# Two attention layers and a routed feed-forward on eight cores: query halves of sequence 1 four ticks later, its values ahead of them, two expert loads behind all stacking transfers, no zeros behind the first values

## The chip, the cores and the metric

One Trainium2 chip, all 8 cores, one launch. Each core works on 2 of the 16 sequences, so the cores run the same program on different data and exchange nothing. The metric is the device time of the slowest core in microseconds (us); lower is better.

## The reference, cut to what matters

```python
h   = mha(ln(x), ln(x), ln(x), W1..., causal=True)      # 16 heads of 16, 256 rows, width 256
x   = x + mha(h, ctx, ctx, W2..., causal=False)          # second layer: queries h, keys and values ctx
xn  = ln(x)
s   = xn @ W_gate + b_gate                               # 8 experts, the two best are kept
y   = sum_e w[e] * (relu(xn @ W1[e] + b1[e]) @ W2[e] + b2[e])
out = x + y
```

Everything is float32. The kernel gets that from TensorE by splitting each operand of a projection into a high part (a rounding copy) and a low part (the difference to it), and adds three products: high by high, high by low, low by high.

## The kernel before, in words

The two sequences of a core and the two layers give four units: unit 0 and 1 are sequence 0 and 1 in the causal layer, unit 2 and 3 the same in the second layer. A unit has 16 heads, taken as two halves of eight, so there are eight half units m = 0 to 7. Every head gets scores twice: once as queries by keys into `s_bank` (line 973), from which VectorE takes the row maxima (lines 641, 644; in the second layer 637), and once transposed with the maxima subtracted into `t_bank` (line 986), from which ScalarE takes the exponentials (line 500). GpSimd masks the causal ones (line 472), and TensorE multiplies groups of four heads by the values (line 1007).

**Ticks.** Each engine's program walks over the same numbered ticks, and tables say what stands at which tick: `S_START` and `T_START` place the eight heads of a half unit (scores of half unit 0 at ticks 0 to 7, of 1 at 9 to 16, of unit 1 from 17; transposed ones from ticks 13, 22, 30, ...), `VALUES_AT` the value groups (group 3 at tick 30), `JOBS_AT` everything else on TensorE, `SPLITS_AT` and `LOADS_AT` the weights. A tick is only a place in the order: an engine goes on when what it waits for is there. So each engine is a queue written out by hand. A job of `LATE` is read out of its bank one tick later.

**Jobs named below.** `k1`, `q1`, `v1` project keys, queries and values of the causal layer (two halves per sequence for `k1` and `q1`: numbers 0 and 1 are sequence 0, numbers 2 and 3 sequence 1), `k2`, `q2`, `v2` those of the second layer. `xt` is a transpose, `fold` and `foldb` join two weights, `mt` m transposes the maxima of half unit m (line 953); ScalarE copies them to `mrow` (line 541) and issues a small DMA from its own queue that puts them beside the queries (line 507), and the transposed scores of half unit m wait for it.

**Stacking.** Projected keys and queries are first written to staging tiles: high part by ScalarE (line 578), low part by VectorE (line 734). SyncE (SP) then issues SBUF to SBUF DMAs: 6 per unit for keys (`fill_keys`, line 346), 4 or 8 for queries (`fill_queries`, line 362; in the causal layer both halves of a sequence go together as four pairs of 256 KB, once the second half has been read). The staging place of the queries is single, so ScalarE writes the queries of sequence 1 only after all four transfers of sequence 0 have landed (`queries_stacked` in `evacuate`). VectorE takes the low part in its own order, behind the row maximum of the same tick.

**Weights.** Load j brings weights 2j and 2j + 1 (512 KB); 3 to 10 are the expert pairs up and down 0 to 7. Split n is ScalarE's high copy (line 489) at the tick of `SPLITS_AT` and the low part a tick later, by GpSimd (line 465) for n in `POOL_SPLITS`, else by VectorE (line 607). Weights 6 and 7 come with load 3, 8 and 9 with load 4, and so on. Two raw places (`sums`, `raw_own`) are used in turn, so load j waits for the splits of load j - 2.

**Zeros.** `keep_warm` (line 800) multiplies zeros on TensorE into a bank that nobody reads at that time.

## Time and profile before

| | us |
|---|---|
| median of 3 runs | 167.29 (166.99 to 167.94) |
| the profiled execution | 167.84 |
| its slowest core (core 4), first to last instruction | 166.1 |
| its other cores | 161.0 to 165.1 |
| busy on core 4: TensorE, VectorE, ScalarE, GpSimd | 152.1, 103.9, 92.7, 75.0 |

The spans of the cores differ by 5 us although the program is the same. The rows further down are of core 4 unless a group says otherwise; PE is TensorE, DVE VectorE, ACT ScalarE, POOL GpSimd, and a q behind the name means that the engine's sequencer issues a DMA.

### The profile page before, as it was taken

Reading aid. Unit: us, or ns where it says so; the run is one execution under the profiler, and the core shown is the slowest. Engines: PE = TensorE matmul, PEld = TensorE weight load, DVE = VectorE, ACT = ScalarE, POOL = GpSimd, SP = SyncE. Lnnn points to the kernel's source line nnn. Section 1 sums busy time; section 2 is a strip of 40 time slices with the busy share of each in tenths; the row PEclk is TensorE's granted clock in tenths of the full one; section 3 lists DMA queues with packets and bytes.
Section 4 is the critical chain, followed back from the end, with each engine's and each line's share of the span. In section 5 each row is a group of like instructions: output and inputs, shape, how many; then the busy total and the mean of one; then the engine's idle time right before and its main releaser. Section 6 shows DMA issues by size and latency. Waiting matters only on the chain.

```text
span 166.1 us, 3449 instructions; the slowest of 8 cores (161.0 to 166.1 us)
## 1 busy us (share of the span) xinstructions
PE 152.1 (92%) x1235; PEld 131.0 (79%) x1235; DVE 103.9 (63%) x323; ACT 92.7 (56%) x184; POOL 75.0 (45%) x89
## 2 busy tenths in 40 slices
PE   6999998488879999995999999999999999999991
PEld 5878887366658788854977677697999999999991
DVE  1368353999799937994569795412955855652443
ACT  3046161736867989542869675878443354635430
POOL 8748963795997965511300000114361514453410
PEclk9999999999999999998699999999999999999999
DMA  4998897587263636695271000000000000100001
GB/s 118 255 290 243 220 210 243 133 204 181 91 142 124 190 128 146 135 296 128 43 167 48 2 0 6 2 4 0 0 0 4 0 2 4 63 0 0 4 0 63
DMA packets 15708, 16.15 MB, mean 97 GB/s; under 512 B 1515, under 2 KB 14539, under 8 KB 15691
## 3 DMA queue, kind: packets, MB, share of 16 engines
q1 hardware_dynamic: 15611, 15.86, 36.1%
q8 instruction: 10, 0.16, 0.5%
q14 instruction: 7, 0.06, 0.1%
q10 hardware_dynamic: 80, 0.07, 0.1%
HBM read 7.98 MB, written 0.52 MB: 51 GB/s over the span
## 4 chain that ended last, share of the span: by engine, by line
PE 73%; DMA 10%; DVE 6%; SPq 4%; ACT 3%; issue 1%; ACTq 0%; POOL 0%; DVEq 0%; POOLq 0%
PE g_bank L810 21%; PE s_bank L810 11%; PE t_bank L986 8%; PE o_bank L1007 8%; PE s_bank L973 8%; PE o_bank L800 7%; DMA stack_q<-staging_q 4%; PE g_bank L818 4%; DMA raw_own<-in_w 3%; DMA stack_q<-mrow 3%; SPq L346 2%; PE g_bank L928 2%; SPq L362 2%; PE g_bank L934 1%; DVE s_bank L644 1%
## 5 line engine op out<-in xcount | busy, mean ns | idle before, releaser
L500 ACT ACTIVATE prob<-t_bank 128x384 f32<-128x384 f32 (+1 forms) x64 | 32.8, 543 | 10.7 <-PE t_bank L986 9.2
L973 PE MATMUL s_bank<-stack_k,stack_q 128*128 128x256 f32 x128 | 29.4, 314 | 5.5 <-DVE mx L644 4.5
L973 PEld LDWEIGHTS s_bank<-stack_k,stack_q 128*128 128x128 f32 x128 | 19.7, 193 | 11.8 <-issue 7.6
L986 PE MATMUL t_bank<-stack_q,stack_k 128*128 128x256 f32 x128 | 26.4, 296 | 2.5 <-DMA stack_q<-mrow 1.9
L986 PEld LDWEIGHTS t_bank<-stack_q,stack_k 128*128 128x128 f32 x128 | 19.6, 193 | 4.9 <-DMA stack_q<-mrow 2.3
L477 POOL TENSOR_TENSOR staging_q<-raw_own,staging_q 128x512 fp32r<-128x512 f32 x10 | 13.0, 1296 | 22.8 <-ACT staging_q L561 22.7
L637 DVE TENSOR_REDUCE mx<-s_bank 128x2 f32<-128x512 f32 x32 | 20.7, 685 | 2.3 <-PE s_bank L973 1.9
L810 PE MATMUL g_bank<-act_t,w_up 128*128 128x256 f32 x132 | 17.6, 283 | 0.0
L810 PEld LDWEIGHTS g_bank<-act_t,w_up 128*128 128x128 f32 x132 | 16.3, 188 | 0.7 <-issue 0.4
L406 POOL TENSOR_TENSOR rstd<-rstd,cst 128x2 f32<-128x2 f32 x4 | 3.1, 774 | 28.3 <-DVE rstd L619 27.3
L800 PE MATMUL o_bank<-staging_q 128*128 128x512 f32 x47 | 14.6, 454 | 1.4 <-POOL staging_q L410 1.4
L1007 PE MATMUL o_bank<-prob,val 128*32 128x256 f32 (+1 forms) x256 | 15.4, 358 | 0.0
L472 POOL TENSOR_SCALAR_AFFINE_SELECT prob<-prob 128x256 f32<-128x256 f32 x32 | 13.8, 448 | 3.7 <-ACT prob L500 3.3
L644 DVE CUSTOM_DVE_ANT_0 s_bank<-s_bank,cst 128x256 f32<-128x256 f32 x32 | 14.8, 463 | 0.0
L727 DVE SCALAR_TENSOR_TENSOR sums<-g_bank,wexp,sums 128x256 f32<-128x256 f32 x20 | 8.8, 479 | 8.0 <-PE g_bank L810 7.8
L800 PEld LDWEIGHTS o_bank<-staging_q 128*128 128x128 f32 x47 | 10.2, 224 | 3.5 <-POOL staging_q L410 1.4
L810 PE MATMUL g_bank<-w_down,staging_q 128*128 128x256 f32 x84 | 11.2, 282 | 0.0
L477 POOL TENSOR_TENSOR o_t<-x_in,o_t 128x512 fp32r<-128x512 f32 x5 | 6.4, 1287 | 10.2 <-ACT o_t L561 10.2
L1007 PEld LDWEIGHTS o_bank<-prob,val 128*32 128x32 f32 x256 | 6.7, 109 | 4.9
L641 DVE CUSTOM_DVE_ANT_0 s_bank<-s_bank,cst 128x128 f32<-128x128 f32 x32 | 9.7, 303 | 1.3 <-PE s_bank L973 1.0
L556 ACT ACTIVATE raw_own<-g_bank,bias 128x256 f32<-128x256 f32 x14 | 5.9, 471 | 8.3 <-PE g_bank L810 8.3
L818 PE MATMUL g_bank<-act_t,w_att 128*128 128x256 f32 x72 | 10.3, 287 | 0.1
(146 smaller groups left out, 290.7 us busy)
## 6 DMA issues: line engine op xcount, KB each, us to landing
stack_k<-w_down SPq DMA_DIRECT2D x24, 128.0 KB, 3.0
stack_q<-staging_q SPq DMA_DIRECT2D x8, 256.0 KB, 4.7
sums<-in_w SPq DMA_DIRECT2D x4, 512.0 KB, 5.3
raw_own<-in_w SPq DMA_DIRECT2D x4, 512.0 KB, 4.6
stack_q<-staging_q SPq DMA_DIRECT2D x16, 128.0 KB, 2.7
prob<-in_watt SPq DMA_DIRECT2D x3, 512.0 KB, 7.3
x_in<-in_x SPq DMA_DIRECT2D x2, 256.0 KB, 4.3
prob<-in_ctxT SPq DMA_DIRECT2D x1, 512.0 KB, 11.4
```

The lines of the kernel that those rows point to most:

```text
L472: nc.gpsimd.affine_select(out=diagonal, in_=diagonal, compare_op=ALU.is_ge, fill=0.0, base=0, pattern=[[0, 2], [1, P]], channel_multiplier ...
L477: nc.gpsimd.tensor_tensor(hid[number % HIDDEN][:, LO], relu[number % HIDDEN][:], hid[number % HIDDEN][:, HI], ALU.subtract).then_inc(hid_l ...
L500: nc.scalar.activation(prob[:, h % HALF, low:], t_bank[n % 2][:, low:], ACT.Exp, scale=HD ** -0.5) \
L637: nc.vector.tensor_reduce(mx[q][:, :, col:col + 1], s[:, :].rearrange("p (c k) -> p c k", c=2), AX.X, ALU.max).then_inc(max_done, 1)
L641: nc.vector.tensor_tensor_reduce(out=s[:, 0:P], in0=s[:, 0:P], in1=cst[:, CAUSAL + P:CAUSAL + 2 * P], scale=1.0, scalar=-3e38, op0=ALU.add ...
L644: nc.vector.tensor_tensor_reduce(out=s[:, S:2 * S], in0=s[:, S:2 * S], in1=cst[:, CAUSAL:CAUSAL + 2 * P], scale=1.0, scalar=-3e38, op0=ALU ...
L800: nc.tensor.matmul(o_bank[:], zeros[:, 0:P], zeros, start=True, stop=True)
L810: last = nc.tensor.matmul(g[:, o * D:(o + 1) * D], still[:, a, c, o * P:(o + 1) * P], moving[:, b, c, :], start=(c == 0 and a == b), stop= ...
L818: last = nc.tensor.matmul(g[:, 0:S], weights[:, a, c, o * P:(o + 1) * P], data[:, b, c, :], start=(c == 0 and a == b), stop=(c == C2 - 1 a ...
L973: return nc.tensor.matmul(s_bank[g % 2][:, c * S:(c + 1) * S], stack_q[q][:, at(h), c * P:(c + 1) * P], stack_k[q][:, at(h), h % 2, :], st ...
L986: return nc.tensor.matmul(t_bank[n % 2][:, col:col + S], stack_k[u % B][:, at(h), h % 2, c * P:(c + 1) * P], stack_q[u % B][:, at(h), :], ...
L1007: last = nc.tensor.matmul(o_bank[32 * i:32 * i + 32, lo:base + S], val[q][:, c, h, :], src, start=(c == 0), stop=(c == 1), skip_group_chec ...
```

## The change

Only tables change. (1) The eight zero products behind `v1` 0 at tick -3 go. (2) `q1` 2 and 3 move from ticks 1 and 2 to 6 and 7, `v1` 1 from tick 3 to 4, where it now stands ahead of them and joins `LATE`; the context of sequence 1 is split at tick 8 instead of 5. (3) Load 3 moves from tick -2, where SP had it between the query transfers of sequence 0 and the key transfers of sequence 1, to tick 8, behind the query transfers of sequence 1. (4) Loads 9 and 10 move from ticks 38 and 54 to 68 and 70, behind the last key and query transfers. (5) Splits follow: 4 to 7 from ticks 8, 8, 8, 12 to 10, 12, 17, 18; 8 to 15 from 15 to 34 to 20 to 35; 16 and 17 from 38 to 44 and 46; 18 to 21 from ticks 54, 56, 59, 67 to 76, 78, 81, 84.

```diff
-WARM_AFTER = {-19: 6, -3: 8, 3: 1, 4: 1, 5: 1, 6: 1, 7: 1, 8: 1}
+WARM_AFTER = {-19: 6, 3: 1, 4: 1, 5: 1, 6: 1, 7: 1, 8: 1}
...
-    -2: [("xt", 1), ("foldb", 0), ("fold", 0), ("k1", 2)], -1: [("k1", 3)], 1: [("q1", 2)], 2: [("q1", 3)], 3: [("v1", 1)],
+    -2: [("xt", 1), ("foldb", 0), ("fold", 0), ("k1", 2)], -1: [("k1", 3)], 4: [("v1", 1)], 6: [("q1", 2)], 7: [("q1", 3)],
...
-LOADS_AT = {-2: [3], 12: [4], 17: [5], 21: [6], 25: [7], 35: [8], 38: [9], 54: [10]}
+LOADS_AT = {8: [3], 13: [4], 19: [5], 23: [6], 27: [7], 35: [8], 68: [9], 70: [10]}
...
-CTX_SPLIT = (3, 5)
+CTX_SPLIT = (3, 8)
```

TensorE's order at the start, from the product `v1` 0 or what follows it. L825 is `xt` 1, L886 and L880 are `foldb` and `fold`, L818 the halves of `k1` and `q1` (6 matmuls each), L810 `v1` 1, L973 scores (2 per head). Before:

```order
L800 MATMUL o_bank<-staging_q 128x512 x8
L825 MATMUL g_bank<-cst,res_1 128x128 x4
L886 MATMUL g_bank<-bias,prob 128x1 x4
L880 MATMUL g_bank<-prob 128x256 x4
L818 MATMUL g_bank<-act_t,w_att 128x256 x12
L973 MATMUL s_bank<-stack_k,stack_q 128x256 x4
L818 MATMUL g_bank<-act_t,w_att 128x256 x6
L973 MATMUL s_bank<-stack_k,stack_q 128x256 x2
L818 MATMUL g_bank<-act_t,w_att 128x256 x6
L973 MATMUL s_bank<-stack_k,stack_q 128x256 x2
L810 MATMUL g_bank<-w_att,act_t 128x256 x12
```

And in the changed kernel:

```order
L818 MATMUL g_bank<-act_t,w_att 128x256 x12
L973 MATMUL s_bank<-stack_k,stack_q 128x256 x8
L800 MATMUL o_bank<-staging_q 128x512
L973 MATMUL s_bank<-stack_k,stack_q 128x256 x2
L810 MATMUL g_bank<-w_att,act_t 128x256 x12
L800 MATMUL o_bank<-staging_q 128x512
L973 MATMUL s_bank<-stack_k,stack_q 128x256 x2
L800 MATMUL o_bank<-staging_q 128x512
L973 MATMUL s_bank<-stack_k,stack_q 128x256 x2
L818 MATMUL g_bank<-act_t,w_att 128x256 x6
```

Four heads of scores now stand ahead of any further projection, and seven ahead of the first query half.

GpSimd's order from the masks of the first transposed scores on (L472, one per head). L465 with w_up or w_down is the low part of an expert weight, L438 the residual. Before:

```order
L465 TENSOR_TENSOR w_down<-sums,w_down 128x512
L472 AFFINE_SELECT prob<-prob 128x256 x3
L465 TENSOR_TENSOR w_up<-raw_own,w_up 128x512
L472 AFFINE_SELECT prob<-prob 128x256 x3
L465 TENSOR_TENSOR w_down<-raw_own,w_down 128x512
L472 AFFINE_SELECT prob<-prob 128x256 x2
L465 TENSOR_TENSOR w_up<-sums,w_up 128x512
L472 AFFINE_SELECT prob<-prob 128x256 x3
L438 TENSOR_TENSOR x_in<-x_in,rows 128x256 x2
L472 AFFINE_SELECT prob<-prob 128x256 x5
```

And in the changed kernel, where four more masks follow the last row shown:

```order
L472 AFFINE_SELECT prob<-prob 128x256 x5
L465 TENSOR_TENSOR w_up<-sums,w_up 128x512
L472 AFFINE_SELECT prob<-prob 128x256
L465 TENSOR_TENSOR w_down<-sums,w_down 128x512
L472 AFFINE_SELECT prob<-prob 128x256 x2
L465 TENSOR_TENSOR w_up<-raw_own,w_up 128x512
L472 AFFINE_SELECT prob<-prob 128x256
L465 TENSOR_TENSOR w_down<-raw_own,w_down 128x512
L472 AFFINE_SELECT prob<-prob 128x256 x2
L438 TENSOR_TENSOR x_in<-x_in,rows 128x256 x2
L472 AFFINE_SELECT prob<-prob 128x256
L465 TENSOR_TENSOR w_up<-sums,w_up 128x512
```

Value group 3 needs masks 1 to 16. Behind the fifth mask there stood two low parts (behind masks 6 and 8) and a residual; now there stand five low parts and the residual.

SP's order at the end of the stacking, as a piece of the difference (L346 keys and L362 queries of unit 3, L316 loads 9 and 10):

```order
 L362 DMA stack_q<-staging_q 128x1x256 x8
+L346 DMA stack_k<-w_down 16x8x256 x6
+L362 DMA stack_q<-staging_q 128x1x256 x8
 L316 DMA sums<-in_w 128x4x256
 L316 DMA raw_own<-in_w 128x4x256
-L346 DMA stack_k<-w_down 16x8x256 x6
-L362 DMA stack_q<-staging_q 128x1x256 x8
```

The two loads have moved from ahead of unit 3's fourteen transfers to behind them.

## Rows read from the trace of the kernel before

**Rows 1.** Spans and mean granted TensorE clock of two cores.

```profile
core 0: 161.0 us, clock 0.997
core 4: 166.1 us, clock 0.990
```

**Rows 2.** Busy us per engine (PE, PEld, DVE, ACT, POOL), granted clock, DMA share, GB/s.

```profile
28.00:30.00 2.00, 0.41 (x3) 0.10 (x1) 0.86 (x4) 1.58 (x3) 0.00 (x0) 1.00 0.68 206
...
78.00:80.00 2.00, 2.00 (x12) 2.00 (x11) 0.00 (x0) 1.70 (x3) 1.00 (x1) 0.50 0.00 0
...
140.00:150.00 10.00, 10.00 (x84) 9.70 (x83) 6.10 (x17) 4.41 (x10) 5.16 (x4) 1.00 0.08 26
```

**Rows 3.** Timeline of TensorE, 17 to 55 us: start, us, what, idle before.

```profile
17.05 2.02 PE L800 MATMUL o_bank<-staging_q 128*128 128x512 f32 x8
...
23.39 0.64 PE L973 MATMUL s_bank<-stack_k,stack_q 128*128 128x256 f32 x4
...
30.32 0.51 PE L973 MATMUL s_bank<-stack_k,stack_q 128*128 128x256 f32 x2 [1.91 <-DVE mx L644]
...
32.06 0.48 PE L973 MATMUL s_bank<-stack_k,stack_q 128*128 128x256 f32 x2 [1.01 <-DVE mx L644]
...
34.09 0.38 PE L953 MATMUL g_bank<-cst,mx 128*8 128x128 f32 x2 [0.16 <-DVE mx L644]
...
54.07 0.86 PE L1007 MATMUL o_bank<-prob,val 128*32 128x256 f32 x16
```

**Rows 4.** The chain that ended last, 21 to 41 us: start, us, what.

```profile
21.22 7.09 DMA stack_q<-staging_q
...
35.87 5.03 DMA raw_own<-in_w
```

**Rows 5.** Transfers into the query stack, 10 to 45 us.

```profile
DMA to landing us min/median/max: 3.6/4.7/7.1
```

**Rows 6.** Timeline of SP: the DMA issues.

```profile
30.68 4.38 SPq L362 DMA_DIRECT2D stack_q<-staging_q  x4
...
67.24 0.55 SPq L316 DMA_DIRECT2D sums<-in_w  x1
```

**Rows 7.** Timeline of ScalarE where it takes the maxima of half unit 1.

```profile
42.20 0.36 ACT L541 ACTIVATE wexp_stack<-g_bank 8x256 fp32r<-8x256 f32 x1
```

**Rows 8.** Timeline of GpSimd, 46 to 53 us.

```profile
46.21 1.29 POOL L465 TENSOR_TENSOR w_up<-sums,w_up 128x512 fp32r<-128x512 f32 x1
...
49.00 1.42 POOL L438 TENSOR_TENSOR x_in<-x_in,rows 128x256 f32<-128x256 f32 x2
...
51.54 0.79 POOL L472 TENSOR_SCALAR_AFFINE_SELECT prob<-prob 128x256 f32<-128x256 f32 x2 [0.75 <-ACT prob L500]
```

**Rows 9.** Timeline of TensorE on core 4, 77 to 84 us.

```profile
77.57 0.50 PE L986 MATMUL t_bank<-stack_q,stack_k 128*128 128x256 f32 x2 [1.71 <-DMA stack_q<-mrow]
...
83.44 0.38 PE L953 MATMUL g_bank<-cst,mx 128*8 128x128 f32 x2
```

**Rows 10.** The chain that ended last, at 73 us.

```profile
72.98 4.55 DMA stack_q<-mrow
```

**Rows 11.** Timeline of core 0 at the same place in the program, all engines.

```profile
70.78 0.51 ACTq L507 DMA_DIRECT2D stack_q<-mrow  x1
...
73.50 0.40 PE L986 MATMUL t_bank<-stack_q,stack_k 128*128 128x256 f32 x2
...
75.62 0.51 PE L986 MATMUL t_bank<-stack_q,stack_k 128*128 128x256 f32 x2 [0.30 <-ACT prob L500]
...
78.44 0.38 PE L953 MATMUL g_bank<-cst,mx 128*8 128x128 f32 x2
```

**Rows 12.** Timeline of ScalarE on core 4, 78 to 103 us.

```profile
78.30 0.63 ACT L489 ACTIVATE w_down<-sums 128x512 fp32r<-128x512 f32 x1 [3.21 <-DMA stack_k<-w_down]
...
102.03 1.08 ACT L500 ACTIVATE prob<-t_bank 128x512 f32<-128x512 f32 x2 [1.38 <-PE t_bank L986]
```

**Rows 13.** The page's section on DMA issues: count, KB each, us to landing.

```profile
raw_own<-in_watt SPq DMA_DIRECT2D x1, 512.0 KB, 12.7
```

More of the change, by code:

```diff
@@ L116 @@
 SPLITS_AT = {
-    -6: [2], 0: [3], 8: [4, 5, 6], 12: [7], 15: [8], 18: [9], 20: [10], 21: [11], 27: [12], 29: [13], 32: [14],
-    34: [15], 38: [16, 17], 54: [18], 56: [19], 59: [20], 67: [21],
+    -6: [2], 0: [3], 10: [4], 12: [5], 17: [6], 18: [7], 20: [8], 22: [9], 25: [10], 26: [11], 29: [12], 31: [13],
+    33: [14], 35: [15], 44: [16], 46: [17], 76: [18], 78: [19], 81: [20], 84: [21],
 }
-LOADS_AT = {-2: [3], 12: [4], 17: [5], 21: [6], 25: [7], 35: [8], 38: [9], 54: [10]}
+LOADS_AT = {8: [3], 13: [4], 19: [5], 23: [6], 27: [7], 35: [8], 68: [9], 70: [10]}
 LN1_STATS, LN1_NORM = -5, -3
-CTX_SPLIT = (3, 5)
+CTX_SPLIT = (3, 8)
 GATE_SPLIT, B2_REST = 10, 13
```

2 rows, old and new, of the table LATE are left out of this document.

## The prediction

> **What bounds the kernel now.** I read the spans of the cores first, then busy time in stretches, then TensorE's timeline, then the chain and the other engines at each wait found there.
>
> The time is that of the slowest core, and the cores run the same program, yet core 4 takes 5.1 us more than core 0 [rows 1]. From the stretches: late in the kernel TensorE is busy 10.00 of 10 us, at 28 us only 0.41 of 2, and for 78 to 80 us it has a granted clock of 0.50, that is 1.2 of 2.4 GHz [rows 2]. So the kernel has a head in which TensorE waits, one weak place near 77 us, and for the rest TensorE sets the pace: whatever the head saves is handed on whole, unless a new wait eats it.
>
> In the head, TensorE's timeline has two large waits, 1.91 us before the scores at 30.32 and 1.01 us before those at 32.06, both for a row maximum of VectorE [rows 3]. The maximum is only the messenger. The chain has behind it the last pair of query transfers of sequence 0, issued at 21.22 and landed 7.09 us later at 28.3 [rows 4], and then ScalarE's write of the queries of sequence 1: VectorE stands at the low part of `q1` 2, which waits for ScalarE, which waits for the single staging place. The other transfers into the query stack took a median of 4.7 us [rows 5]; the slow one had load 3 and the next keys beside it.
>
> The weak place: the first transposed scores of half unit 4 begin at 77.57, after 1.71 us of idle time in which TensorE waits for the small DMA with the maxima [rows 9]. It took 4.55 us [rows 10]. On core 0 the same DMA was issued at 70.78 and the matmul began at 73.50 with no wait, so it took at most 2.72 [rows 11]. On core 4 the loads 9 and 10, of which the first was issued at 67.24 [rows 6] and the other right behind it, are still landing there. Behind the wait core 4 runs at the half clock, and from there to the next `mt` it takes 83.44 - 77.57 = 5.87 us [rows 9], core 0 78.44 - 73.50 = 4.94 [rows 11].
>
> **The change part by part.** All sums are for core 4 and its own execution, 167.84 us, of which 166.1 are span and 1.7 lie around it; the median of the runs, 167.29, is 0.55 below it.
>
> *Zeros.* The eight take 1.86 us (2.02 in the row, less the overlap with what follows) [rows 3]. Without them `xt` 1, the folds and `k1` end near 21.5 and not 23.4, but the first scores need the first query pair, which lands no earlier than 3.6 us after its issue at about 18.5 [rows 5], near 22.3. So 1.0 of the 1.86 is kept and 0.9 becomes idle. The zeros keep TensorE active, and if the clock fell to one half from there to the third score pair at 25, the loss would be at most half of those 3.5 us, 1.7. I take 0, since 0.41 busy of 2 us at 28 us left the clock at 1.00 [rows 2].
>
> *Query halves behind the scores.* From the first scores (23.39) to `mt` 0 (34.09) are 10.7 us, 2.9 of them the two waits, so 7.8 of work [rows 3]. With seven heads ahead of `q1` 2 the low part no longer blocks maxima of sequence 0; new are short waits for the landing of pairs 2 to 4, about 0.5. `mt` 0 comes near 22.4 + 7.8 + 0.5 = 30.7 instead of 34.1. What moves back is VectorE's work on `q1` 2 and 3, still done near 31.0, so that SP begins the query transfers of sequence 1 at 31.0, as before (30.68 [rows 6]). Behind `mt` 0, VectorE has both low parts, two of `k2` and the split of weight 4 between eight maxima, which costs about 0.8 of the 3.4. So ScalarE takes the maxima of half unit 1 near 39.6, not 42.20 [rows 7]: 2.6 earlier.
>
> *Load 3 and the splits of the first experts.* SP is through with the queries at 31.0 + 4.4 = 35.4 [rows 6]; the load that stood there before took 5.03 to land [rows 4], so load 3 lands near 40.4. ScalarE comes to its split (weight 6, tick 17) at 39.6 + 0.4 for the copy [rows 7] + 0.5 for the issue of the maxima (0.51 on core 0 [rows 11]) = 40.5, so it waits next to nothing, and GpSimd begins the low part near 41.0. From here GpSimd has no pause: five low parts of 1.25 us (1.29 as the row has it, less the overlap), one residual of 1.4, and masks 6 to 16, eleven of 0.4 [rows 8], together 6.2 + 1.4 + 4.3 = 11.9. Value group 3 waits for mask 16 and comes at 52.9 instead of 54.07 [rows 3]. Of the 2.6 us, 1.2 are left. **The head gives 1.2.** Bounds: each us that load 3 lands later than 40.5 costs one; 7.1 us, the slowest transfer into the stack [rows 5], in place of 5.0 gives -0.8; a GpSimd chain that is partly hidden gives up to the 2.6.
>
> *The last two loads.* Without 1 MB in flight ahead of it I give the maxima DMA of half unit 4 the 2.7 us of core 0 plus a margin for the six key transfers that remain beside it: it lands 0 to 0.3 after the scores end. **1.6 of the 1.71**. Then the stretch of 5.87 us: without the wait before it the clock should stay up, 4.94 as on core 0, and core 0's own 0.30 wait at 75.62 for an exponential [rows 11] goes too. That exponential stands behind the split of weight 19, which waited for the keys (3.21 us on core 4 [rows 12]) and has moved to tick 78. 5.87 - 4.64 = **1.2**.
>
> *Four splits at ticks 76 to 84.* Each is a copy of about 0.6 us on ScalarE (the row of 0.63 [rows 12]) among exponentials that feed TensorE. At tick 81 ScalarE idles 1.38 before a pair of exponentials of 1.08 [rows 12]. Cost between 0 and 4 x 0.6 = 2.4 if nothing hid them. The row nearest to the two at ticks 81 and 84 has 1.38 idle, so these are mostly hidden; the two at ticks 76 and 78 stand where exponentials come closer and TensorE can be held up by part of a copy. I take **-0.4**. VectorE's two low parts and GpSimd's two lie in their idle time; the weights are used from tick 96 on, some 20 us later.
>
> *Other moves* (splits 8 to 17) ride in idle time of ScalarE and GpSimd once group 3 is through: 0, at most 0.5.
>
> Sum on core 4: 1.2 + 1.6 + 1.2 - 0.4 = 3.6, so a span of 162.5. Core 0, with neither wait nor half clock, gives by the same steps almost the same span: its group 3 is bound by GpSimd too. So the 5 us between the cores shrink to about one, and the slowest is whichever gets a late load or a stretch at the half clock; I add 0.4 for that. 162.9 + 1.7 = 164.6 us. That is 3.2 below the own execution of before and 2.7 below the median, 1.6%.
>
> **A rule against the change.** The maxima DMA goes out on ScalarE's queue, the loads on SP's; beside keys and queries alone core 0's took 2.7 at most and core 4's 4.55 [rows 10, 11], both with the loads ahead of it. The Trainium skill, DMA: Bandwidth & Descriptors, section on queues, rings and completion order, has each DMA engine turn between its queue rows packet by packet, so that a small transfer of one row does not stand behind the whole backlog of another. By that rule moving the loads would not shorten the small DMA and the 1.6 would stay lost. I come back to it as a rival.
>
> **The rivals.**
> - *The late DMA stays late.* The keys alone delay it. For: core 0 had the loads ahead too and no wait, so the loads are not enough to make one. Against: core 4's loads landed late. The 1.6 is gone and with it 0.9 for the clock: 3.6 - 2.5 = 1.1, 167.84 - 1.1 + 0.4 = 167.1, 0.1% below the median. The rule named above ends here.
> - *The head gives nothing.* Load 3 lands at 41.7, or GpSimd's chain has another microsecond: group 3 at 54.1; 164.6 + 1.2 = 165.8. For: GpSimd gets five low parts where it had two in that stretch. Against: the DMA queue is otherwise empty by then.
> - *The head gives all 2.6.* ScalarE is fed earlier or the masks overlap better than the sum has it: 164.6 - 1.4 = 163.2. Against: GpSimd was already near its limit there, with 0.75 idle before two masks [rows 8].
> - *Slower.* Load 3 gets stuck behind eight query transfers and load 4. ScalarE then stands in tick 17 with exponentials behind it, TensorE two ticks later. From 164.6 to 168.1 are 3.5, so it must land at 40.5 + 3.5 = 44, 8.6 us after its issue. Only a load at the start of the kernel took longer, 12.7 us [rows 13]; the one in the same place took 5.03 [rows 4]. Result 168.2 or more.
>
> **How the numbers follow.** Between 163.2 and 165.8 with the middle part gained: 0.80, of which the forecast itself, 164.0 to 165.2, has 0.45, the head with nothing 0.20, the head with all 0.15. The late DMA stays: 0.10. Slower: 0.05. Faster still than 163.2: 0.05. The range is 163.0 to 166.8. A measurement of this kernel tells about 0.5%, 0.84 us: below 166.45 is faster. That holds all of the 0.85 and a little of the late DMA: faster 0.87, same 0.08, slower 0.05.
>
> **What would show it.** Right: no wait over 0.3 us for VectorE before the fifth to eighth head of scores; `mt` 0 near 30.7 and of half unit 1 near 38.7; GpSimd without a gap from 41 to 53 and group 3 of the values waiting for a mask; no wait for the maxima DMA at half unit 4 and no half clock behind it on most cores; spans of the cores within 2 us. Wrong: ScalarE idle for load 3 by over 1 us, a half clock between 22 and 30 us on most cores (the zeros were needed), new waits for exponentials over 0.5 us between ticks 76 and 88, or the small DMA still at 4 us.

## The result, and the profile after

The changed kernel takes 172.0 us in the median against 167.5 us of the kernel before on the same chip: a ratio of 1.0254 (95% interval 1.0198 to 1.0309), so 2.5% slower, where 1.6% faster was forecast. The profiled execution took 173.41 us. Spans of its cores:

```profile
core 0: 164.8 us, clock 0.988
core 1: 171.6 us, clock 0.960
core 2: 164.3 us, clock 0.987
core 3: 166.7 us, clock 0.980
core 4: 165.1 us, clock 0.988
core 5: 164.3 us, clock 0.988
```

Cores 6 and 7 have 165.7 and 165.1. They answer to [rows 1]: core 4 is 1.0 us shorter, core 0 is 3.8 us longer, and core 1 stands 4.9 us above core 3 and 5.9 or more above the rest. Without core 1 the mean of the cores is 165.1, where the eight of before had 163.3. So core 4, the slowest of before, which had the wait at half unit 4 to lose, is not typical: most cores became longer. Two things are to be explained: why core 4 gained 1.0 instead of 3.6, and what happened on core 1. TensorE on core 4, from the first scores to value group 3 and then around half unit 4 (start, us, what, idle before and its releaser):

```profile
23.33 0.71 PE L973 MATMUL s_bank<-stack_k,stack_q 128*128 128x256 f32 x4 [0.91 <-DMA stack_q<-staging_q]
...
31.64 0.38 PE L953 MATMUL g_bank<-cst,mx 128*8 128x128 f32 x2
...
36.80 0.50 PE L986 MATMUL t_bank<-stack_q,stack_k 128*128 128x256 f32 x2 [1.78 <-DMA stack_q<-mrow]
...
40.51 0.63 PE L953 MATMUL g_bank<-cst,mx 128*8 128x128 f32 x2
...
55.13 0.86 PE L1007 MATMUL o_bank<-prob,val 128*32 128x256 f32 x16 [1.08 <-POOL prob L472]
...
77.71 0.39 PE L986 MATMUL t_bank<-stack_q,stack_k 128*128 128x256 f32 x2
...
81.93 0.38 PE L953 MATMUL g_bank<-cst,mx 128*8 128x128 f32 x2
```

Against [rows 3] and [rows 9]: the first scores start where they did (23.39), the first `mt` is 2.45 us earlier (34.09), and value group 3 is 1.06 later (54.07). Half unit 4 has no wait left, and from there to the next `mt` it takes 4.22 us instead of 5.87. The gain of the first `mt` is lost in two places, and the first of them is the new wait of 1.78. The kernel before had 0.16 at the same place, by these rows of its ScalarE and TensorE on core 4:

```profile
34.50 0.38 ACT L541 ACTIVATE mrow<-g_bank 8x256 fp32r<-8x256 f32 x1 [2.23 <-PE g_bank L953]
34.91 1.09 ACTq L507 DMA_DIRECT2D stack_q<-mrow  x1
...
37.90 0.50 PE L986 MATMUL t_bank<-stack_q,stack_k 128*128 128x256 f32 x2 [0.16 <-DMA stack_q<-mrow]
...
41.26 0.38 PE L953 MATMUL g_bank<-cst,mx 128*8 128x128 f32 x2
```

The changed kernel, core 4, ScalarE and then SP:

```profile
31.14 0.69 ACT L578 ACTIVATE staging_q<-g_bank,bias 128x512 fp32r<-128x512 f32 x1 [0.49 <-PE g_bank L818]
31.73 0.62 ACT L601 ACTIVATE act_t<-prob 128x512 fp32r<-128x512 f32 x1
32.25 0.36 ACT L541 ACTIVATE mrow<-g_bank 8x256 fp32r<-8x256 f32 x1
32.64 1.16 ACTq L507 DMA_DIRECT2D stack_q<-mrow  x1
...
42.28 0.63 ACT L489 ACTIVATE w_up<-sums 128x512 fp32r<-128x512 f32 x1 [0.73 <-DMA sums<-in_w]
```
```profile
32.43 4.34 SPq L362 DMA_DIRECT2D stack_q<-staging_q  x4
36.81 0.61 SPq L316 DMA_DIRECT2D sums<-in_w  x1
```

Before, SP had issued the four query transfers from 30.68 on and was through with them at 35.06 [rows 6], and the small DMA with the maxima went out at 34.91; 2.99 us later TensorE went on. Now it goes out at 32.64, together with the first of the four, and TensorE goes on 4.16 us later. In the mean of the eight cores it is 3.12 before and 4.11 now. The clock of TensorE follows (busy us of PE, PEld, DVE, ACT, POOL, then granted clock, DMA share, GB/s, core 4 after):

```profile
34.00:36.00 2.00, 1.01 (x7) 0.67 (x6) 1.25 (x5) 2.00 (x4) 1.47 (x4) 1.00 0.95 154
36.00:38.00 2.00, 0.98 (x6) 0.80 (x7) 2.00 (x13) 0.87 (x3) 1.38 (x2) 1.00 0.84 227
38.00:40.00 2.00, 1.99 (x10) 2.00 (x11) 1.76 (x11) 0.90 (x3) 1.13 (x3) 0.56 0.94 221
40.00:42.00 2.00, 2.00 (x13) 1.85 (x12) 1.35 (x9) 1.18 (x3) 0.82 (x3) 0.59 0.96 289
```

TensorE was busy 1.99 of the 4 us from 34 to 38, then the clock is mostly at its lower level, 1.2 of 2.4 GHz, up to 42. All eight cores show such a stretch, the latest of them up to 44; on core 4 of before the same views have it busy 3.34 of these 4 us and a clock of 1.00 in each.

The second place is load 3 (the chain that ended last, core 4) and GpSimd behind it:

```profile
36.81 5.44 DMA sums<-in_w
```
```profile
42.99 1.29 POOL L465 TENSOR_TENSOR w_up<-sums,w_up 128x512 fp32r<-128x512 f32 x1 [1.28 <-ACT w_up L489]
...
51.91 1.73 POOL L465 TENSOR_TENSOR w_up<-sums,w_up 128x512 fp32r<-128x512 f32 x1
53.59 1.49 POOL L472 TENSOR_SCALAR_AFFINE_SELECT prob<-prob 128x256 f32<-128x256 f32 x4
```

There is no gap from 42.99 to the mask for which value group 3 waits 1.08 us at 55.13. Between the `mt` of half units 2 and 3, where this row of GpSimd lies, every core but core 1 takes 10.3 us, and 7.5 before.

Core 1, the slowest. VectorE, GpSimd and TensorE there:

```profile
54.73 4.16 DVE L607 TENSOR_TENSOR w_down<-sums,w_down 128x512 fp32r<-128x512 f32 x1 [0.35 <-ACT w_down L489]
```
```profile
54.25 1.28 POOL L465 TENSOR_TENSOR w_up<-sums,w_up 128x512 fp32r<-128x512 f32 x1
55.48 1.49 POOL L472 TENSOR_SCALAR_AFFINE_SELECT prob<-prob 128x256 f32<-128x256 f32 x4
56.93 1.41 POOL L438 TENSOR_TENSOR x_in<-x_in,rows 128x256 f32<-128x256 f32 x2
```
```profile
59.59 0.51 PE L973 MATMUL s_bank<-stack_k,stack_q 128*128 128x256 f32 x2 [2.81 <-DVE mx L644]
```

The low part of weight 11 takes 0.68 us where nothing is beside it. Here it began 0.48 us after a low part of GpSimd and ended at 58.89, 0.55 us after the end (58.34) of the last of the seven GpSimd operations shown, which stand without a gap. The row maxima stand behind it on VectorE, and TensorE stands for 2.81 us. On core 4 VectorE began ahead, at 51.5, and took 0.98, and GpSimd's low part behind it took the 1.73 of the row at 51.91. In the kernel before VectorE also began second, 0.08 us after GpSimd's low part at 46.21 [rows 8], but got in behind that one operation (core 4):

```profile
46.29 1.75 DVE L607 TENSOR_TENSOR w_down<-sums,w_down 128x512 fp32r<-128x512 f32 x1
```

An operation that has begun and is held in this way while the other engine goes on is called locked out below, and the event a lockout. Core 1 also had load 3 on its chain (the chain that ended last), longer in flight than the 5.0 us forecast:

```profile
37.93 6.68 DMA sums<-in_w
```

Core 1 is behind core 4 by 1.2 us at `mt` 0 and at `mt` 1, by 3.5 at `mt` 2, and by 6.5 from `mt` 3 to the end. So of its 6.5 us 1.2 come at the start, 2.3 with the late load and a stretch at half the clock, and 3.0 in the stretch where the low part is held.

### The profile page after: what moved, and what is told of

Read it like the earlier page. It is cut to its first block, busy times and chain, and to the rows that moved or that the text cites. A ratio compares the mean times of both kernels' runs of the same rounds, so it can differ in the third digit from the quotient of the medians.

```text
span 171.6 us, 3433 instructions; the slowest of 8 cores (164.3 to 171.6 us)
## 1 busy us (share of the span) xinstructions
PE 153.9 (90%) x1227; PEld 132.6 (77%) x1227; DVE 105.7 (62%) x323; ACT 92.4 (54%) x184; POOL 74.6 (43%) x89
## 4 chain that ended last, share of the span: by engine, by line
PE 63%; DVE 11%; DMA 11%; SPq 5%; ACT 5%; issue 3%; ACTq 1%; POOL 0%; DVEq 0%
PE g_bank L810 22%; PE s_bank L810 10%; PE s_bank L973 8%; PE o_bank L1007 7%; PE t_bank L986 6%; DMA prob<-in_watt 5%; DMA sums<-in_w 4%; PE g_bank L818 4%; DVE w_down L607 2%; DVE mx L637 2%; SPq L362 2%; DMA stack_q<-staging_q 2%; SPq L346 2%; ACT prob L500 1%; PE g_bank L928 1%
## 5 line engine op out<-in xcount | busy, mean ns | idle before, releaser
L973 PE MATMUL s_bank<-stack_k,stack_q 128*128 128x256 f32 x128 | 30.9, 328 | 6.2 <-DVE mx L644 3.7
L986 PE MATMUL t_bank<-stack_q,stack_k 128*128 128x256 f32 x128 | 27.9, 309 | 4.0 <-ACT prob L500 2.3
L973 PEld LDWEIGHTS s_bank<-stack_k,stack_q 128*128 128x128 f32 x128 | 21.4, 207 | 12.8 <-issue 5.3
L986 PEld LDWEIGHTS t_bank<-stack_q,stack_k 128*128 128x128 f32 x128 | 21.0, 206 | 6.8 <-ACT prob L500 3.9
L472 POOL TENSOR_SCALAR_AFFINE_SELECT prob<-prob 128x256 f32<-128x256 f32 x32 | 13.7, 446 | 10.1 <-ACT prob L500 10.0
L810 PE MATMUL g_bank<-act_t,w_up 128*128 128x256 f32 x132 | 17.5, 283 | 0.0
L810 PEld LDWEIGHTS g_bank<-act_t,w_up 128*128 128x128 f32 x132 | 16.3, 188 | 0.7 <-issue 0.4
L1007 PE MATMUL o_bank<-prob,val 128*32 128x256 f32 (+1 forms) x256 | 16.7, 383 | 0.0
L465 POOL TENSOR_TENSOR w_up<-sums,w_up 128x512 fp32r<-128x512 f32 x3 | 3.8, 1280 | 26.9 <-ACT w_up L489 26.9
L800 PE MATMUL o_bank<-staging_q 128*128 128x512 f32 x39 | 12.3, 457 | 1.4 <-POOL staging_q L410 1.4
L818 PE MATMUL g_bank<-act_t,w_att 128*128 128x256 f32 x72 | 10.3, 287 | 1.4 <-DVE act_t L666 1.4
L810 PE MATMUL g_bank<-w_down,staging_q 128*128 128x256 f32 x84 | 11.2, 282 | 0.0
L800 PEld LDWEIGHTS o_bank<-staging_q 128*128 128x128 f32 x39 | 8.6, 227 | 3.0 <-POOL staging_q L410 1.4
L818 PEld LDWEIGHTS g_bank<-act_t,w_att 128*128 128x128 f32 x72 | 9.2, 188 | 1.9 <-DVE w_att L607 1.8
```

The lines of the kernel that those rows point to most:

```text
L472: nc.gpsimd.affine_select(out=diagonal, in_=diagonal, compare_op=ALU.is_ge, fill=0.0, base=0, pattern=[[0, 2], [1, P]], channel_multiplier ...
L800: nc.tensor.matmul(o_bank[:], zeros[:, 0:P], zeros, start=True, stop=True)
L810: last = nc.tensor.matmul(g[:, o * D:(o + 1) * D], still[:, a, c, o * P:(o + 1) * P], moving[:, b, c, :], start=(c == 0 and a == b), stop= ...
L818: last = nc.tensor.matmul(g[:, 0:S], weights[:, a, c, o * P:(o + 1) * P], data[:, b, c, :], start=(c == 0 and a == b), stop=(c == C2 - 1 a ...
L973: return nc.tensor.matmul(s_bank[g % 2][:, c * S:(c + 1) * S], stack_q[q][:, at(h), c * P:(c + 1) * P], stack_k[q][:, at(h), h % 2, :], st ...
L986: return nc.tensor.matmul(t_bank[n % 2][:, col:col + S], stack_k[u % B][:, at(h), h % 2, c * P:(c + 1) * P], stack_q[u % B][:, at(h), :], ...
```

## The experiments

Each ratio is to the kernel before, measured on the same chip in the same job, with its 95% interval.

**Tail alone.** Before, with the last two loads and splits 18 to 21 late:

```diff
-    34: [15], 38: [16, 17], 54: [18], 56: [19], 59: [20], 67: [21],
+    34: [15], 38: [16, 17], 76: [18], 78: [19], 81: [20], 84: [21],
-LOADS_AT = {-2: [3], 12: [4], 17: [5], 21: [6], 25: [7], 35: [8], 38: [9], 54: [10]}
+LOADS_AT = {-2: [3], 12: [4], 17: [5], 21: [6], 25: [7], 35: [8], 68: [9], 70: [10]}
```

> The kernel before with only the tail of the change: loads 9 and 10 at ticks 68 and 70, splits 18 to 21 at ticks 76, 78, 81, 84. Theory T (the tail gains on its own: no wait for the maxima transfer of half unit 4, at the price of half a microsecond for the four late splits): the slowest core loses its 1.9 us wait and gains 0.5, about 166 us against 167.5, no core over 1 us of wait at half unit 4. Rival (the tail's late splits cost more than the wait): 168 or more.

Measured 166.65 us, ratio 0.9936 (0.9911 to 0.996). No core waits at half unit 4 (core 4, TensorE):

```profile
75.62 0.39 PE L986 MATMUL t_bank<-stack_q,stack_k 128*128 128x256 f32 x2
...
79.86 0.38 PE L953 MATMUL g_bank<-cst,mx 128*8 128x128 f32 x2
```

4.24 us for the stretch that took 5.87 [rows 9]. Seven cores have 160.5 to 163.0 us, core 7 165.9. Core 7 stands 3.02 and 1.00 us for row maxima in the head, the two waits of the kernel before. So the tail part of the change works.

**Query halves alone.** Before, with `v1` 1 ahead of `q1` 2 and 3 at ticks 6 and 7:

```diff
-... 1: [("q1", 2)], 2: [("q1", 3)], 3: [("v1", 1)],
+... 4: [("v1", 1)], 6: [("q1", 2)], 7: [("q1", 3)],
-CTX_SPLIT = (3, 5)
+CTX_SPLIT = (3, 8)
```

> The kernel before with only the query halves of sequence 1 four ticks later, the values ahead of them and the context split at tick 8; zeros, loads and splits as before. Theory Q (the loss is in the later splits and load 3, which pile five low parts on GpSimd): this one is 1 to 2 us faster than before, 166. Theory M (the loss starts with the halves: their transfers meet the small maxima transfer of half unit 0, TensorE waits 1.8 us and the clock falls to one half on every core): the wait and the half clock near 37 us are there in this one too, 167.5 to 169.

Measured 170.42 us, ratio 1.0121 (1.0027 to 1.0216). The wait before the first transposed scores is there with load 3 in its old place (core 0):

```profile
40.33 0.51 PE L986 MATMUL t_bank<-stack_q,stack_k 128*128 128x256 f32 x2 [2.68 <-DMA stack_q<-mrow]
```

and all cores have a half clock behind it. So load 3 in its new place is not needed for it. The time lies above the 167.5 to 169 expected with this theory. In this kernel the small DMA is also issued later, 2.6 us behind `mt` 0 on every core and not 1.0 as in the changed kernel; the fourth kernel below shows why.

**Zeros back.** The changed kernel with `-3: 8` in `WARM_AFTER` again.

> The changed kernel with the eight zero products put back. Theory Z (their absence drops the clock and that is the loss): below 168.5, no half clock between 22 and 45 us. Theories Q and M: within 1 us of the changed kernel, 171 to 172, half clock near 38 us on most cores as there; only the half clock near 26 us of two cores goes.

Measured 174.07 us, ratio 1.0394 (1.0342 to 1.0447): 2 us slower than the changed kernel, where both remaining theories had expected 171 to 172. The zeros are not what it lacks. Nor do they keep the clock up at the start: four of the eight cores have a stretch at the half clock between 24 and 32 us, two in the changed kernel. The low part of weight 11 was held on two cores here, longest on core 5:

```profile
50.62 5.28 DVE L607 TENSOR_TENSOR w_down<-sums,w_down 128x512 fp32r<-128x512 f32 x1 [0.34 <-ACT w_down L489]
```

**Load 3 and splits 4 to 17 in their old places.** The changed kernel with

```diff
-LOADS_AT = {8: [3], 13: [4], 19: [5], 23: [6], 27: [7], 35: [8], 68: [9], 70: [10]}
+LOADS_AT = {-2: [3], 12: [4], 17: [5], 21: [6], 25: [7], 35: [8], 68: [9], 70: [10]}
```

and the splits up to 17 at the ticks of before.

> The changed kernel with load 3 back at tick -2 and loads 4 to 8 and splits 4 to 17 where they were; halves, no zeros and late tail as changed. Theory Q: five to six us of the slowest core come back, 164.5 to 166, since the fourth value group no longer waits for GpSimd and no low part of VectorE stands beside a full GpSimd. Theory M: half of it stays, 168.5 to 170.

Measured 167.37 us, ratio 1.000 (0.9965 to 1.0035). No low part of VectorE over 1.75 us, no core far behind the others (162.6 to 165.2). The time lies between the two expectations. Moving load 3 and the splits thus cost 2.5% (this kernel and the changed one were measured in different jobs, each against the kernel before), most of it on the slowest core. The wait for the maxima DMA remains (core 1), with the half clock behind it on every core:

```profile
38.05 0.53 PE L986 MATMUL t_bank<-stack_q,stack_k 128*128 128x256 f32 x2 [2.54 <-DMA stack_q<-mrow]
```

Only a part of this wait is the DMA's. ScalarE on the same core, where `mt` 0 was at 31.70:

```profile
31.79 1.14 ACT L489 ACTIVATE w_att<-raw_own 128x512 fp32r<-128x512 f32 x2
32.83 0.62 ACT L489 ACTIVATE w_up<-sums 128x512 fp32r<-128x512 f32 x1
...
34.26 0.95 ACTq L507 DMA_DIRECT2D stack_q<-mrow  x1
```

Splits 4 to 6, back at tick 8, stand ahead of the copy of the maxima. The small DMA goes out 2.56 us behind `mt` 0, where the changed kernel has 1.00 and the kernel before, with the same splits at tick 8 but its query halves long through, 0.85 in the mean.

**Zeros alone.** Before without its eight zeros (`WARM_AFTER` without `-3: 8`).

> The kernel before without its eight zero matmuls, nothing else changed. The zeros took 1.86 us. The first query pair still lands no earlier than about 22.3, so up to 1.0 us could be kept ahead of the first scores; the waits for the maxima of q1 2 and q1 3 (1.91 and 1.01) stay. Putting the zeros back into the changed kernel cost 2 us. Theory 'zeros are pure cost': first scores near 22.4 instead of 23.4 and a time of 166.5 to 167.0 against 167.5, since the late landing at 28.3 takes a part back. Theory 'the zeros hold the clock': a stretch at the half clock near 26 us on most cores and 168 or more.

Measured 168.55 us, ratio 1.0033 (0.9997 to 1.007): nothing that can be told from no change. Two theories were stated and neither came out: the time is not lower, and the half clock stands between 24 and 38 us on four of the eight cores, not on most (before on one). The two slowest cores, 5 and 3, are made by half unit 4, here core 5:

```profile
78.26 0.69 PE L986 MATMUL t_bank<-stack_q,stack_k 128*128 128x256 f32 x2 [2.00 <-DMA stack_q<-mrow]
```

**Weight 11 on GpSimd.** The changed kernel with 11 added to `POOL_SPLITS`.

> The changed kernel with the low part of weight 11 on GpSimd instead of VectorE. Theory lockout (the slowest core is made by one VectorE low part that is held 4 to 5 us beside an unbroken GpSimd): no low part of VectorE over 2 us on any core, no core 4 us behind the others, while GpSimd's chain to value group 3 gets 1.2 longer everywhere: 169 to 170. Theory that the slowest core is made by something else (its half-clock stretches or its late load): the outlying core stays and the time is 172 to 174.

Measured 170.65 us, ratio 1.0124 (1.0024 to 1.0224). The core far behind the others is gone (165.2 to 168.8 us), which speaks for the lockout, and the chain is longer (value group 3 waits 2.12 us for a mask on core 0). But the expectation that no low part of VectorE would take over 2 us failed, and the time is above its 169 to 170: the lockout has only moved to VectorE's next low part, that of weight 12, now on all cores with 3.16 to 3.45 us (core 0, VectorE and GpSimd):

```profile
55.76 3.45 DVE L607 TENSOR_TENSOR w_up<-raw_own,w_up 128x512 fp32r<-128x512 f32 x1
```
```profile
55.78 1.14 POOL L472 TENSOR_SCALAR_AFFINE_SELECT prob<-prob 128x256 f32<-128x256 f32 x3
56.87 1.44 POOL L438 TENSOR_TENSOR x_in<-x_in,rows 128x256 f32<-128x256 f32 x2
58.24 0.42 POOL L472 TENSOR_SCALAR_AFFINE_SELECT prob<-prob 128x256 f32<-128x256 f32 x1
```

It ended at 59.21, again 0.55 us behind GpSimd's last operation in the row (58.66).

**Residual later.** The changed kernel with `RESIDUAL = (50, 52)` instead of `(25, 30)`.

> The changed kernel with the two residual sums of GpSimd moved from ticks 25 and 30 to ticks 50 and 52. Theory GpSimd chain (value group 3 waits for a mask behind five low parts): group 3 comes 1.0 to 1.4 us earlier on cores without a lockout, and the lockout, if it stays, is shorter by the residual's 1.4: 169.5 to 170.7. Theory that load 3 and not GpSimd sets value group 3: no change, 172.

Measured 168.84 us, ratio 1.0061 (1.0014 to 1.0109): 1.9% less than the changed kernel by the two ratios and better than the 169.5 to 170.7 expected, for two residual sums of 1.4 us each, one of them ahead of value group 3, moved out of the row. No low part of weight 11 is over 1.07 us, TensorE waits for no mask, and no core is over 166.9. The stretch from `mt` 2 to `mt` 3 is 8.9 to 9.4 us, where it was 10.3 on seven cores of the changed kernel and 13.3 on core 1. So the gain is larger than the 1.4 us of the chain, since the slowest core had the lockout.

**Both halves behind the first `mt`.** The fourth kernel with `q1` 2 at tick 9, `q1` 3 at tick 10, context split at 11, splits 4 to 7 at 8, 11, 12, 13 and load 4 at 13.

> The early-splits kernel (load 3 in its old place, tail loads and late splits as changed, no zeros) with query half 2 of sequence 1 at tick 9 behind the first mt, half 3 at tick 10, context split at tick 11. Theory 'queries in the way of the maxima DMA': the small DMA of half unit 0 is issued ahead of sequence 1's query transfers, so the 1.8 us wait before the first transposed scores and the half clock near 38 to 41 are gone on most cores, and the scores of half unit 1 are not late: 165 to 166.5 against 167.4 of the early-splits kernel. Theory that the wait comes from the loads and not from the queries: the wait stays, or the scores of half unit 1 now wait for their queries, 167.5 to 169.

Measured 172.41 us, ratio 1.025 (1.0177 to 1.0323), outside both expectations. The wait in question is gone: no core waits for the maxima DMA there. But other work has taken its place, as `mt` 0 and the first transposed scores are still 4.7 us apart on core 0, where core 4 of the kernel before had 3.8 and the changed kernel 5.2. The time is lost further on, where load 4 now stands behind the query transfers and ScalarE stands at its split (core 0):

```profile
47.46 0.63 ACT L489 ACTIVATE w_up<-raw_own 128x512 fp32r<-128x512 f32 x1 [6.17 <-DMA raw_own<-in_w]
```

**One half behind it.** As the one before, with `q1` 2 back at tick 6, `q1` 3 at tick 9, context split at 9, splits 5 and 6 at 10 and 11, 8 at 17, load 4 at 12.

> The early-splits kernel with only query half 3 of sequence 1 moved behind the first mt (tick 9, half 2 stays at tick 6), so that the four query transfers are issued behind the small maxima DMA; context split at tick 9, splits 5 and 6 at ticks 10 and 11, split 8 at tick 17, load 4 as before at tick 12. In the later kernel the first transposed scores waited for nothing, but load 4 was issued at 39.5 and ScalarE stood 6.2 us at its split. Theory M (the small DMA is slow because it meets the query transfers): the wait of 2.5 to 2.8 us at the first transposed scores is gone on every core, no half clock near 38; with load 4 issued near 37.5 and its split two ticks later ScalarE waits at most 2 us: value group 3 at 52.0 to 54.0 and a time of 165 to 166.5. If the lateness of the transfers is only handed on to load 4 and the splits: ScalarE waits 3 us or more at the split of weight 8, and 167.5 or more.

Measured 171.58 us, ratio 1.0198 (1.0119 to 1.0277). Again no wait for the maxima DMA. But just ahead of the first transposed scores TensorE now stands for a row maximum (core 0), and seven of the eight cores have a half clock between 36 and 44 us all the same:

```profile
35.12 0.47 PE L973 MATMUL s_bank<-stack_k,stack_q 128*128 128x256 f32 x2 [1.42 <-DVE mx L644]
```

And again ScalarE stands for load 4 (core 0):

```profile
44.20 0.63 ACT L489 ACTIVATE w_up<-raw_own 128x512 fp32r<-128x512 f32 x1 [3.37 <-DMA raw_own<-in_w]
```

The second expectation holds, and the half clock near 38 is not gone as the first had it. Load 4 can't go earlier: its raw place is freed by the split of weight 5, and that overwrites the weight which `q1` 3 still reads. So a place for the queries behind the maxima hands the lateness on to the weights.

**Tail and zeros.** The first kernel without the zeros.

> The tail kernel (before with loads 9, 10 and splits 18 to 21 late) without the eight zeros. The zeros alone gave nothing when they were removed from the kernel before (1.0033 with 0.9997 to 1.007); most of that run's slowest cores had the wait at half unit 4, which the tail removes. Expected the same as the tail kernel, 0.5 us better if the first scores keep their earlier start: 166.0 to 166.8. If the missing zeros cost a half clock near 30 on two or three cores: 167.2 or more.

Measured 164.97 us, ratio 0.9837 (0.978 to 0.9894). This beats both kernels: 1.6% less than before, and better than the 166.0 to 166.8 expected, although six of the eight cores have a half clock between 28 and 38 us. Its slowest core still has the two old waits for the maxima in the head (core 4):

```profile
31.35 0.50 PE L973 MATMUL s_bank<-stack_k,stack_q 128*128 128x256 f32 x2 [1.40 <-DVE mx L644]
33.09 0.71 PE L973 MATMUL s_bank<-stack_k,stack_q 128*128 128x256 f32 x2 [1.01 <-DVE mx L644]
```

**A middle place.** The first kernel with `q1` 2 and 3 at ticks 4 and 5, `v1` 1 at 3, context split at 6.

> The tail kernel, zeros kept, with the query halves of sequence 1 at ticks 4 and 5 instead of 1 and 2 (values ahead of them as before, context split at tick 6). It asks whether a middle place gets both: VectorE no longer stands at a low part ahead of maxima (1.9 and 1.0 us on core 4 of before), while the four query transfers go out about 1.5 us ahead of the small maxima DMA and not together with it. If so: first mt 1.5 to 2.5 us earlier on the cores that had the two waits, wait at the first transposed scores at most 1.5, and 165.3 to 166.3. If the wait there only takes the place of the others, as in the halves kernel: 167 or more with half clocks near 38.

Measured 167.45 us, ratio 0.9972 (0.9935 to 1.0009), no better than the first kernel's 0.9936. The first `mt` comes 0.6 us earlier in the mean of the cores (32.7 against 33.3 before) and the first transposed scores no earlier (37.6 against 37.3): the second expectation, a wait that takes the place of the others, though only one core has a half clock near 38.

Two of these kernels and the changed one make a ladder in which each differs from the next by one part:

| kernel | ratio | 95% interval |
|---|---|---|
| tail late, no zeros | 0.9837 | 0.978 to 0.9894 |
| + query halves at ticks 6 and 7 | 1.0000 | 0.9965 to 1.0035 |
| + load 3 and splits 4 to 17 moved = the change | 1.0254 | 1.0198 to 1.0309 |

The stages show where each step loses (us, means over the eight cores of the profiled execution; behind the first column each one is the stretch from the `mt` before):

| kernel | `mt` 0 at | to `mt` 1 | to `mt` 2 | to `mt` 3 | to `mt` 4 | to `mt` 5 | span |
|---|---|---|---|---|---|---|---|
| before | 33.3 | 7.2 | 8.0 | 7.5 | 15.1 | 9.5 | 163.3 |
| tail late, no zeros | 33.9 | 7.3 | 7.8 | 7.5 | 15.1 | 7.8 | 162.8 |
| + query halves | 31.8 | 10.4 | 8.2 | 7.5 | 15.1 | 7.8 | 164.0 |
| = the change | 31.8 | 8.9 | 7.9 | 10.7 | 15.7 | 7.8 | 166.0 |
| the change, residual later | 32.4 | 9.0 | 7.9 | 9.1 | 15.9 | 7.8 | 165.3 |

With the old splits the query halves win 2.2 us at `mt` 0 and lose 3.1 behind it: 1.6 because ScalarE's splits of tick 8 are ahead of the copy of the maxima, 1.1 because the small DMA takes longer, the rest behind it. In the changed kernel those splits have moved, and it stands 0.4 us ahead of the kernel without the halves at `mt` 2. Its loss comes behind that, where GpSimd's row lies. So the 1.6% of the middle step is the price of the halves with the old splits, and not their price in the changed kernel.

## Why the prediction was wrong, step by step

**Three terms failed.** On core 4, for which the sum was made, "SP begins the query transfers of sequence 1 at 31.0" and with it load 3 at 40.4: they came at 32.43 and 42.25, and the head lost 1.06 where it was to give 1.2. The maxima of half unit 1, forecast for 39.6, were taken at 41.17. And the 0.4 for the slowest core was 6.5. Core 4 for the sizes, as in the prediction; the ladder and the stages for the cause.

*Zeros, 1.0 kept.* Of the 1.0 us, 0.06 is left on core 4 (23.33 against 23.39), since the first scores wait 0.91 for the query pair: the landing estimated at 22.3 was too early. The bound, a half clock with a loss up to 1.7, applied to some cores: two had a half clock near 26. In the whole time the zeros were dispensable, 0.3% slower with the wait at half unit 4 still there (no change by the interval), 1.0% faster without it (0.9936 to 0.9837). Why that differs is not settled; the two were measured in different jobs.

*Query halves: `mt` 0 at 30.7.* It came at 31.64, late by what the zeros did not give; from the first scores it took 8.31 us where 8.3 was summed. This half of the step was right. What follows, the maxima of half unit 1 at 39.6, was not. The prediction moved VectorE's work back behind `mt` 0 and charged it 0.8, but named neither ScalarE's work ahead of the copy to `mrow` nor the small DMA beside the queries. The working even had "SP begins the query transfers of sequence 1 at 31.0" and `mt` 0 at 30.7, that is, the two at the same time, and used the coincidence only for SP. It read such a collision at half unit 4 [rows 10] and not at half unit 0, where the change created it. Of the 2.45 us won at `mt` 0, 0.75 were left at the next one. The 1.7 lost are 0.2 from `mt` 0 to the issue of the small DMA, 1.2 from there to the matmul (4.16 instead of 2.99), and 0.35 of a stretch that runs in part at the half clock (3.71 us from 36.80 to 40.51, where it was 3.36 before, from 37.90 to 41.26). That the query transfers are what makes the DMA slow is the reading that fits: it took 2.99 us where they had all but gone out. The two kernels with `q1` 3 behind the maxima do not prove it, as there other work of TensorE and VectorE fills the same time.

*Load 3 at 40.4, GpSimd from 41.0, chain 11.9: value group 3 at 52.9.* **Here core 4 lost its gain.** The working had the query work of sequence 1 "still done near 31.0". But `q1` 3 ran on TensorE from 30.23, ScalarE's copy of it from 31.14 and VectorE's low part up to 32.36, and only then did SP issue: 1.4 late, 0.9 of it by `mt` 0 and 0.5 that the working had left out. SP was through at 36.77, not 35.4, the load took 5.44 and not 5.03, landed at 42.25, and GpSimd began at 42.99. From there it took 12.1 us, for 11.9 in the sum: this term was right and its start was 2.0 late. So group 3 came at 55.13. On cores 1, 4, 6 and 7 load 3 is on the chain that ended last; on cores 0, 2, 3 and 5 it landed just about when ScalarE came to it, and the chain runs through ScalarE's and VectorE's work behind `mt` 0. So late maxima and late load are near a tie, and by these rows mending one alone would have given little; that was not run. The bound "each us that load 3 lands later costs one" held roughly, and its -0.8 for a transfer of 7.1 us, a landing near 42.5, is close to what came. But in the chances no outcome had this place: "the head gives nothing" stood for a landing at 41.7, "slower" for one at 44.

*Slowest core, +0.4.* Core 1 is 6.5 us above core 4. **This is the largest error of the forecast, and no term of it had this mechanism.** "GpSimd without a gap" was listed as a sign of being right. It is what locks out VectorE's low part, for 3.0 of the 6.5 us, and one core in eight is enough, since the metric is the slowest. [Rows 8] hold GpSimd's low part of 1.29, and the row of VectorE beside it, 1.75 us where 0.68 is its own time, was not read for the prediction. The Trainium skill, SBUF — State Buffer, section on SBUF's two separate sides, has VectorE and GpSimd arbitrate for a shared port pair which whoever starts first keeps for the whole instruction, when VectorE has two SBUF inputs and GpSimd reads SBUF. The trace agrees that the second one is held, in both orders (4.16 behind GpSimd on core 1; GpSimd's 1.73 behind VectorE on core 4). But the hold on core 1 did not end with the instruction that had started first, one of 1.28 us: it lasted through all seven, and there the measurement decides.

*Last two loads, 1.6 + 1.2.* Right in mechanism and near in size. The wait of 1.71 is gone. The DMA was issued at 74.99 and the matmul began at 77.71 unhindered, at most 2.72 us. The stretch to the next `mt` is 4.22, where 4.64 was forecast, so this step gave 1.65 and not 1.2. The rival that the keys alone delay the DMA fell.

*Four splits, -0.4.* From `mt` 5 to the last instruction it is 83.2 us on core 4 (165.1 - 81.9) where it was 82.7 (166.1 - 83.4): -0.5.

*Other moves, 0, at most 0.5.* From value group 3 to half unit 4 it is 22.58 us against 23.50 - 1.71 = 21.79 before: -0.8, above the bound. In the kernel that kept the old splits and had the tail the same stretch is as before (21.62 on core 0), and so is `mt` 3 to `mt` 4 (15.1 us, in the changed kernel 15.7), so the later splits cost it.

Sum on core 4: -1.06 + 1.71 - 0.79 + 1.65 - 0.51 = 1.00, and 166.1 - 1.0 = 165.1, its span; 3.6 were forecast. The remaining 6.5 us to core 1 make the result. The rival "slower" was given 0.05 for a load stuck until 44; on core 1 load 3 landed at 44.61 and ScalarE stood 1.90 us for it, so it too had its part there, but removing the two residual sums from GpSimd's row, with load 3 where it was, took the 3.2 us (172.0 to 168.8) back.

**What stays open.** How much of core 1's 2.3 us between `mt` 1 and `mt` 2 is the late load and how much the half clock; why VectorE got in between two GpSimd operations in the kernel before (1.75 us) and not here; through what the two engines hold each other up, of which the runs show only the times; the size of the zeros' effect. That load 3 alone, without the splits, costs nothing or something was not tried, nor was a kernel in which the small DMA goes out ahead of the query transfers and nothing else moves.

## What to carry to other kernels

When a change moves work on one engine, list what is issued at the same moment on the other queues at the new place, and who waits for the smallest of these transfers: a 2.4 us gain at one point was worth 0.7 at the next, most of it lost in a small DMA that was issued together with four large ones. When a load is moved behind other transfers, add up the work that must be done before they can be issued: 0.5 us left out there came back at the load. And read a difference between two kernels stage by stage before it is called the price of a step, as here the query halves lost 3.1 us behind `mt` 0 with one order of the splits and 1.6 with another. An engine that the forecast packs without a gap is a danger for its neighbour, not a sign of success; look for two-input VectorE operations beside it. And where eight cores run one program and the slowest counts, an event that hits one core in eight costs its full size.

## What the runs showed of the hardware

A VectorE operation on 128x512 with both inputs in SBUF took 0.68 us alone, 1.75 beside one GpSimd operation, and 3.45, 4.16 and 5.28 beside unbroken rows of them; in each of these four cases it ended 0.54 to 0.55 us behind the end of the one or the last. A DMA of 8 KB from ScalarE's queue let TensorE go on 2.99 us after its issue when SP's four query transfers had all but gone out, and 4.16 us after it when they were issued at the same time. By the Trainium skill, DMA: Bandwidth & Descriptors, section on queues, rings and completion order, an engine turns between queue rows packet by packet; the small DMA had indeed landed by 36.80, when SP had only just issued the last of the big ones (36.77), but it took 1.2 us longer beside them. At half unit 4 it took 4.55 us with two loads ahead of it and at most 2.72 without, so moving the loads did shorten it.
